# Score products shared between VectorE and GpSimd, and the value projection and the next layernorm emitted earlier

## What was changed

Half of the score products (those of the imaginary part, `ri == 1`) are computed on GpSimd. Each engine has one of the two product buffers for itself: buffer 0 for VectorE, buffer 1 for GpSimd, in place of a ring of two. The V projection of a group is emitted right behind its scores, ahead of the softmax. The layernorm of the next group is emitted behind that V projection, also ahead of the softmax, no longer after the output projection. The first layernorms of the expert part lose one guard (their transposes keep it).

```diff
+            prod_ev = {0: None, 1: None}
...
-            for g in range(NG):
-                xnT_evs = []
+            def emit_front_ln(g):
+                last = None
                 for tt in range(NT):
...
-                    extra = [group_wo_done] if (g > 0 and tt == 0) else []
-                    e_tr = emit_xn_transpose2(e_ln, xnslot, xnT_f[:], 512, tt * 128,
-                                              extra_after=extra)
+                    e_tr = emit_xn_transpose2(e_ln, xnslot, xnT_f[:], 512, tt * 128)
                     xn_ring.release(xnslot, e_tr)
-                    xnT_evs.append(e_tr)
-                e_xnT = xnT_evs[-1]
+                    last = e_tr
+                return last
+
+            e_xnT_next = emit_front_ln(0)
+            for g in range(NG):
+                e_xnT = e_xnT_next
...
                         for ri in range(2):
                             srcq = qrT if ri == 0 else qiT
                             srck = krT if ri == 0 else kiT
+                            peng = "dve" if ri == 0 else "pool"
+                            prslot = ri
                             for cp in range(4):
-                                prslot, prrel = prod_ring.acquire()
-                                e_pr = S.emit("dve", lambda e, prslot=prslot, cp=cp, gg=gg,
+                                prrel = prod_ev[prslot]
+                                e_pr = S.emit(peng, lambda e, prslot=prslot, cp=cp, gg=gg,
                                               srcq=srcq, srck=srck: e.tensor_mul(
...
-                                prod_ring.release(prslot, e_smm)
+                                prod_ev[prslot] = e_smm
                                 sc_state["last"] = e_smm
 
                 _stop(f"g{g}_q")
+                _stop(f"g{g}_smax")
+                v_last = None
+                for pan in range(8):
+                    pslot, prel = pan_ring.acquire()
+                    e_pan = S.emit("pool", lambda e, pslot=pslot, pan=pan: e.dma_start(
...
+                    pan_ring.release(pslot, lastmm)
+
+                if g + 1 < NG:
+                    e_xnT_next = emit_front_ln(g + 1)
                 e_sc = S.emit("dve", lambda e: e.tensor_scalar_mul(sco[:], PD[1][0:16, 0:512],
...
-                _stop(f"g{g}_smax")
-                v_last = None
-                for pan in range(8):
...
-                    pan_ring.release(pslot, lastmm)
...
-                    e_ln = emit_ln(e_x, slot, xnslot, extra_after=[xnrel] + ffn_guard)
+                    e_ln = emit_ln(e_x, slot, xnslot, extra_after=[xnrel])
```

More of the change, by code:

```diff
@@ L439, in build_program @@
                                     sc_state["first"] = False
-                                prod_ring.release(prslot, e_smm)
+                                prod_ev[prslot] = e_smm
                                 sc_state["last"] = e_smm
                 _stop(f"g{g}_q")
+                _stop(f"g{g}_smax")
[3 more added lines that the diff above has]
+                    e_pan = S.emit("pool", lambda e, pslot=pslot, pan=pan: e.dma_start(
+                        out=wpan[pslot][:].rearrange("p (c n) -> p c n", c=8), in_=wv_p[pan]),
+                        after=[prel], dma=f"pan{pslot}")
+                    lastmm = None
+                    for sub in range(4):
+                        nc_idx = pan * 4 + sub
+                        pp = nc_idx % 2
+                        e_mm = proj_chunk(nc_idx, pslot, e_pan, xnT_f[:], e_xnT, pp)
+                        lastmm = e_mm
+                        vslot, vrel = vt_ring.acquire()
+                        e_ve = S.emit("act", lambda e, nc_idx=nc_idx, pp=pp, vslot=vslot: e.activation(
+                            vt_st[vslot][:], PD[0][:, pp * 512:pp * 512 + 512], AF.Identity,
+                            bias=bvc[:, nc_idx:nc_idx + 1]), after=[e_mm, vrel], ms=True)
+                        bank_ev[("PD0", pp)] = [e_ve]
+                        half = nc_idx % 2
+                        keyt = ("PB3", half)
+                        aftt = [e_ve] + bank_guard(keyt)
+                        last = None
+                        for b4 in range(4):
+                            last = S.emit("pe", lambda e, b4=b4, half=half, vslot=vslot: e.transpose(
+                                PB3[:, half * 1024 + b4 * 128:half * 1024 + b4 * 128 + 128],
+                                vt_st[vslot][:, b4 * 128:b4 * 128 + 128], eyeb[:]),
+                                after=aftt, ms=(b4 == 3))
+                            aftt = []
+                        vt_ring.release(vslot, last)
+                        e_vt = S.emit("dve", lambda e, nc_idx=nc_idx, half=half: e.tensor_copy(
+                            v_tm.rearrange("p (t n) -> p t n", t=4)[:, :,
+                                                                    nc_idx * 128:nc_idx * 128 + 128],
+                            PB3[:, half * 1024:half * 1024 + 512].rearrange("p (t n) -> p t n", t=4)),
+                            after=[last], ms=True)
+                        bank_ev[keyt] = [e_vt]
+                        v_last = e_vt
+                    pan_ring.release(pslot, lastmm)
```

## The computation

```python
xn = _layernorm(x, axis=-1)
# attention over the heads of one token (b, s = 2, 8192; h = 4, d = 1024)
q = (xn @ Wq + bq).reshape(b, s, h, d)
k = (xn @ Wk + bk).reshape(b, s, h, d)
v = (xn @ Wv + bv).reshape(b, s, h, d)
qr, qi = (q * cos(phase), q * sin(phase))
kr, ki = (k * cos(phase), k * sin(phase))
scores = (einsum('bshd,bsgd->bshg', qr, kr) + einsum('bshd,bsgd->bshg', qi, ki)) / sqrt(d)
attn = softmax(scores, axis=-1)
out = einsum('bshg,bsgd->bshd', attn, v)
s = swapaxes(out, 1, 2).reshape(b, s, h * d) @ Wo + bo
# mixture of 8 experts, top 2, dff = 4096, then the gate
g = silu(sum_e gate_e * (silu(xn @ W1[e].T) @ W2[e].T))
x = x + s * g
```

## Baseline

| what | value |
|---|---|
| time, median of 3 runs | 6160.35 us (6148.83 to 6365.28) |
| profiled execution | 6160.35 us |
| its span, slowest core | 6158.8 us (the cores: 6097.0 to 6158.8) |
| TensorE busy | 5057.7 us, 82% of the span |
| VectorE busy | 1635.8 us, 27% |
| ScalarE busy | 1214.1 us, 20% |
| GpSimd busy | 371.8 us, 6% |
| score products (VectorE, 512) | 334.1 us busy |
| chain that ended last | TensorE 73%, VectorE 10%, DMA 7%, ScalarE 5% |

### One profiled run, no edit

One profiled execution on the slowest core, in us unless ns is written; L12 is line 12 of the kernel. 1 busy time (PEld: TensorE's weight loads), 2 busy tenths in 40 slices (PEclk: granted clock), 3 DMA queues, 4 the chain that ended last, 5 costly groups with the idle time before them and its releaser, 6 DMA issues.

```text
span 6158.8 us, 58957 instructions; the slowest of 8 cores (6097.0 to 6158.8 us)
## 1 busy us (share of the span) xinstructions
PE 5057.7 (82%) x22880; PEld 2215.8 (36%) x22880; DVE 1635.8 (27%) x2043; ACT 1214.1 (20%) x2053; POOL 371.8 (6%) x678
## 2 busy tenths in 40 slices
PE   5855874676568453999999999999999999999990
PEld 2222222222222221444444444444444444444440
DVE  2542434243435414211121111112111121111112
ACT  3221321132132213111111111111111111111111
POOL 0000000000000010001000010010100101001000
PEclk9987997899689775999999999999999999999985
DMA  4224432533342262113113131131221312213104
GB/s 91 48 48 82 82 55 38 95 66 62 52 99 42 48 114 53 28 28 55 28 30 53 28 52 31 28 55 28 44 39 28 55 28 42 41 28 55 28 1 133
DMA packets 138928, 314.45 MB, mean 51 GB/s; under 512 B 13474, under 2 KB 50594, under 8 KB 126370
## 3 DMA queue, kind: packets, MB, share of 16 engines
q0 software_dynamic: 121520, 268.50, 27.1%
q1 hardware_dynamic: 17138, 42.18, 2.0%
HBM read 566.50 MB, written 12.58 MB: 94 GB/s over the span
## 4 chain that ended last, share of the span: by engine, by line
PE 73%; DVE 10%; DMA 7%; ACT 5%; issue 4%; DVEq 0%; SPq 0%; ACTq 0%; POOLq 0%
PE PD L818 29%; PE PD L787 29%; PE PD L297 8%; DVE AB L534 4%; PE PD L597 3%; DVE prod L418 3%; PE PD L433 2%; DMA wor<-wo_h 2%; DMA wpan<-wk_p 1%; ACT vt_st L496 1%; DMA s_stg<-s_scr 1%; ACT AB L395 1%; ACT AB L400 1%; PE PD L278 1%; PE PB L505 1%
## 5 line engine op out<-in xcount | busy, mean ns | idle before, releaser
L787 PE MATMUL PD<-AB 128*128 128x512 bf16 x8192 | 1805.4, 381 | 0.0
L829 DVE SCALAR_TENSOR_TENSOR AFr<-PD,gate,AFr 128x1024 f32<-128x1024 f32 x512 | 656.9, 1283 | 2889.9 <-PE PD L818 2889.9
L794 ACT ACTIVATE AB<-PD 128x512 bf16<-128x512 f32 x1024 | 611.4, 597 | 2936.2 <-PE PD L787 2936.1
L787 PEld LDWEIGHTS PD<-AB 128*128 128x128 bf16 x8192 | 806.5, 98 | 977.6 <-issue 47.5
L818 PE MATMUL PD<-wpan,AB 128*128 128x512 bf16 x4096 | 897.7, 380 | 0.8 <-DVE AFr L829 0.8
L297 PE MATMUL PD<-xnT_f,wpan 128*128 128x512 bf16 x3072 | 740.1, 392 | 83.8 <-DMA wpan<-wq_p 35.4
L818 PEld LDWEIGHTS PD<-wpan,AB 128*128 128x128 bf16 x4096 | 400.8, 98 | 487.1 <-issue 11.1
L818 PE MATMUL PD<-xnT_f,AB 128*128 128x512 bf16 x2048 | 489.9, 383 | 0.0
L297 PEld LDWEIGHTS PD<-xnT_f,wpan 128*128 128x128 bf16 x3072 | 288.3, 100 | 474.7 <-issue 207.9
L418 DVE TENSOR_TENSOR prod<-AB 128x1024 bf16<-128x1024 bf16 x512 | 334.1, 689 | 340.5 <-ACT AB L400 196.3
L433 PE MATMUL PD<-prod,sel_s 128*16 128x512 bf16 x1024 | 300.7, 377 | 98.4 <-DVE prod L418 96.3
(11 more groups left out here) (79 smaller groups left out, 1658.5 us busy)
## 6 DMA issues: line engine op xcount, KB each, us to landing
AB<-w1t POOLq DMA_DIRECT2D x256, 256.0 KB, 18.1
wpan<-wk_p POOLq DMA_DIRECT2D x32, 1024.0 KB, 8.7
wpan<-wq_p POOLq DMA_DIRECT2D x32, 1024.0 KB, 8.1
wpan<-wv_p POOLq DMA_DIRECT2D x32, 1024.0 KB, 7.9
wor<-wo_h POOLq DMA_DIRECT2D x64, 512.0 KB, 5.7
wpan<-w2t POOLq DMA_DIRECT2D x128, 256.0 KB, 9.2
x_st<-xr SPq DMA_DIRECT2D x32, 512.0 KB, 4.0
xnT_f<-w2t POOLq DMA_DIRECT2D x64, 256.0 KB, 6.7
```

What stands on the lines that cost most here:

```text
L787: last = S.emit("pe", lambda e, lhs=lhs, dc=dc, pp=pp, g=g: e.matmul(PD[0][:, pp * 512:pp * 512 + 512], lhs, xnT_ffn[:, dc * 2048 + g * 51 ...
L794: e_sil = S.emit("act", lambda e, fc=fc, pp=pp: e.activation(hT[:, fc * 512:fc * 512 + 512], PD[0][:, pp * 512:pp * 512 + 512], AF.Silu), ...
L829: e.scalar_tensor_tensor(acc[:, t16 * 1024:t16 * 1024 + 1024], PD[bi][:], gate[:, t16 * 8 + ex:t16 * 8 + ex + 1], acc[:, t16 * 1024:t16 * ...
```

## A guess before measuring

The prediction took the score stage to be bound by products made serially through one buffer per engine, with weight loads behind them: 6160 + 520 + 200 + 110 + 30 - 20 = 7000 us, range 6680 to 7250.

## On the chip

The edit cost 15.7% of the run time.

The kernel after the change is slower: the ratio of its time to that of the kernel before is 1.157, 95% interval 1.154 to 1.159. Its undisturbed executions took 7111.77, 7113.65 and 7118.87 us, those of before 6146.76 to 6160.35 us.

The account below looks back on a forecast made before the run.

Parts of the forecast that it names:

- Its mechanism: Score stage: four products in a row through one buffer per engine, TensorE taking them in order, so nothing overlaps within each four.
- 520 + 110 + 30: Score stage: about 520 us for serial products, about 110 us for TensorE's lower clock, 30 us for engines hindering each other.
- the price of the lower clock: Score matmuls: TensorE, mostly waiting, may fall to the lower clock, 0.2 us for each of 512 products, about 110 us.
- 8.6 + 3T for a pair: Score stage: time in us for eight products, GpSimd product T taken as 1.9 us: 14.3 us, 8.1 more, about 520 over 64.
- The weight loads behind GpSimd's products: Q and V projections: next panels, issued by GpSimd, stand behind its last product; 12 heads x 14 + 4 x 8 = 200 us.
- The two engines hindering each other: VectorE and GpSimd hinder each other; 30 us added.
- The layernorm gains little: Moved layernorm: now ahead of the softmax in VectorE's order, in series again; only 20 us taken off.
- The way to a faster kernel: Score stage: engines work side by side, 98 us of matmul waiting vanishes, three layernorms hide: 5970 us; chance of faster 0.03.

## Afterwards

### Why the prediction had the mechanism right, and which steps of its sum failed

The prediction was 7000 us with a range of 6680 to 7250 us; undisturbed, the kernel took 7114 us, from 6149 us before. Its mechanism held. What failed is the price of the score stage: it forecast 520 + 110 + 30 = 660 us more there, and some 828 us came. That the total still came out only 114 us short is in part luck: two other terms put 64 us too much into the sum and hid that much of the miss.

**The main cause.** With one buffer for each engine, and four products in a row through the same buffer, the score stage became a serial chain: product, two matmuls, next product. A pair of heads (eight products) took 19.1 us in place of 6.16 us; 64 pairs x 12.9 us = 828 of the 965 us. With both halves of the products put back on VectorE, but still one buffer for each half, the kernel took 6585 us, 468 us more than with the old ring of two buffers in the same program (6117 us): so half of the loss comes from the lost double buffering alone (with the lower clock that it brought), with no GpSimd in it. With two buffers for each engine and GpSimd kept, it took 6642 us, some 470 us less than the changed kernel. With one buffer for each engine and their products merely taken in turn, it took 6784 us.

How the 965 us add up, by kernels that differ in one part:

| part | kernels | us |
|---|---|---|
| V and layernorm emitted earlier | 6149 to 6117 | -32 |
| one buffer for each half, all on VectorE | 6117 to 6585 | +468 |
| GpSimd makes half of the products | 6585 to 7114 | +529 |
| of which loads behind its products | 7114 to 6966 with the loads early | 148 |
| of which its slower product in the chain | the rest | 381 |

**The step that failed most: the price of the lower clock.** The prediction foresaw that TensorE, mostly waiting, might fall to the lower clock, and took 0.2 us for each of 512 products, with no row for that figure, as 110 us (0.2 x 512 is 102). The two matmuls of a product took 1.01 us in place of 0.59, since each took 631 ns in place of 377. So the time from a product to the start of the next one in the same buffer grew from 0.85 us to 1.26 us (VectorE) and 1.30 us (GpSimd), by some 0.43 us and not 0.2. For all 512 products 0.42 us are 215 us; the mean of all the score matmuls went 85% of the way (592 ns between 377 and 631), which makes some 182 us by this estimate, in place of 110. TensorE was also busy 38 us longer with the projections (777.9 against 740.1 us), a term that the prediction did not have: in the kernel after, the first of them behind a head's scores ran at a granted clock of 0.50 (342 to 346 us), later ones at 1.00 (350 to 360 us). The granted clock was 0.50 where the kernel after did scores almost alone, and also, without GpSimd, with one buffer for each half, where TensorE waited 0.94 us in each round. Its slower matmuls then lengthen the chain again.

**"8.6 + 3T for a pair", T being a GpSimd product, was the right form.** Each set of four is three full rounds and a handover to the next set. T was taken as 1.9 us, between two VectorE rates, for lack of a row; it measured 2.12 us: 64 x 3 x 0.22 = 42 us too little. The Trainium skill gives an fp32 add of 2048 elements at 4497 ns (GPSIMD Engine Reference, 3.1 Elementwise), so 2.25 us for 1024 by an estimate of half, which was nearer than the guess; the trace agrees with it to 6%, with bf16 in place of fp32. The ratio that the Trainium skill gives there, 1.96 to VectorE, is not what this kernel met: VectorE makes this bf16 product in 0.69 us, so GpSimd was 3.1 times slower.

**The weight loads behind GpSimd's products: right, and a little too dear.** Two panels were taken at 14 us for each of 12 heads and 8 us for V in each of four groups, 200 us. TensorE's wait for Q panels rose from 35.4 to 185.6 us, and one of 29.6 us for V panels came in; with the loads issued before the products the Q wait was 35.2 us, the V wait was gone, and the time fell by 148 us.

**The two engines hindering each other: right in kind, sized too small.** A VectorE product that begins 0.82 us into a GpSimd product takes 1.85 us in place of 0.69 and ends 0.55 us after GpSimd's (293.11 + 1.85 against 292.29 + 2.12 us): nearly its whole work comes after the other has finished. The Trainium skill has this (SBUF — State Buffer, Who interferes with whom: a VectorE instruction with two SBUF inputs contends with a GpSimd instruction that reads SBUF); the trace agrees. Over the whole kernel VectorE's products took 908 ns on average, against 689 before: 256 x 0.219 = 56 us, against 30 taken.

**The layernorm gains little: right.** 20 us were taken off; the reordering by itself gave 32 us, and TensorE's idle time at the layernorm's transposes fell by the same 32 us (254.5 to 222.7 us).

**The way to a faster kernel did not come about.** It needed the two engines side by side. Sharing work over two engines gives that only if each can run ahead of the consumer, and if TensorE takes their results in turn. Here each could run ahead by one product, and TensorE took four of one and then four of the other. And even with two buffers for each engine and the loads early (6510 us), the share on GpSimd cost 393 us against VectorE alone with its ring (6117 us). Better overlap could not have made this share pay within the score stage: four GpSimd products alone take 4 x 2.12 = 8.5 us, and VectorE's ring had a whole pair done in 6.16 us. (Two buffers for each engine together with products in turn was not run; by this estimate it would still lose there.)

How the miss adds up: the change was forecast at 840 us (7000 - 6160) and measured at 965, 125 us more. T gives 42 us, the clock 72 in the products and 38 in the projections, the blocking 26; against that the loads were 52 us too dear and the layernorm's gain 12 us too small. That is 114 us; the other 11 are open, and so is how exactly the 828 us, which take every pair as one in the middle of a head, split up.

What was not taken apart: how much of the 468 us of the single buffer is the lower clock and how much the round at the full clock. In that kernel's rows the round is 1.54 us before the clock falls and 1.96 us after, which puts 0.42 of each 1.96 us down to it; no run held the clock up.

### What to carry to other kernels

Count buffers before engines: a producer with one buffer runs in turn with its consumer, whatever else is idle. Here a ring of two shared by all products on VectorE (6117 us) beat two engines with one buffer each (7114 us, and 6784 us with products in turn). Before work goes to a second engine, compare what its share takes alone with what the stage takes now (8.5 against 6.16 us here), and look at what else stands in that engine's list (here the weight loads) and in what order the consumer takes the two streams. And price a stretch in which TensorE will mostly wait with the matmul durations of a stretch in which it already does.

### What the runs showed of the hardware that was not expected

- A GpSimd product of two 128x1024 bf16 tiles takes 2.12 us, VectorE's 0.69 us.
- The clock closes a loop: with the products on VectorE and one buffer for each half, the round of one product was 1.54 us for the first few products of a head and 1.96 us from then on, at a granted clock of 0.50 (175 to 200 us, scores alone). TensorE had waited 0.94 us of each round before the clock fell.
- VectorE and GpSimd products that overlap hardly share, they queue: 1.85 and 2.58 us for VectorE's 0.69, ending 0.55 us after GpSimd's both times. With the products in turn this cost nothing, since the blocked VectorE product ended (269.76 + 1.85 = 271.61 us) while TensorE was still summing GpSimd's (from 271.20 us), and the round stayed 3.42 us.
